# Weighted values between the second and the third score of an attention step

## What was changed

The call of the weighted values moves from after the fourth score to ahead of the third. The fillers keep their places between the scores. Nothing else changes.

```diff
                         scores(S, 1)
                     for kind, a in items[1:2]:
                         fill(S, kind, a)
+                    if S > 0 and win.attends or S == 0 and win.second:
+                        weighted_values(S)
                     if win.attends:
                         scores(S, 2)
                     for kind, a in items[2:3]:
                         fill(S, kind, a)
                     if win.attends:
                         scores(S, 3)
-                    if S > 0 and win.attends or S == 0 and win.second:
-                        weighted_values(S)
                     for kind, a in items[3:]:
                         fill(S, kind, a)
```

## The program it belongs to

```python
x = x + _L0_conv_ref(_gn(x), ...)   # attention, below
x = x + _L1_conv_ref(_gn(x), ...)   # clustering layer
...
q, k, v = (qkv[0], qkv[1], qkv[2])
attn = jnp.einsum('bhnd,bhmd->bhnm', q, k) * SCALE
attn = jax.nn.softmax(attn, axis=-1)
out = jnp.einsum('bhnm,bhmd->bhnd', attn, v)
```

## The kernel as it stood

| | us |
|---|---|
| median of 3 runs (4732.87 to 4739.38) | 4736.77 |
| profiled execution: time | 4732.58 |
| profiled execution: span | 4730.7 |
| PE busy (97% of the span) | 4592.4 |
| PE weight loads (54%) | 2567.8 |
| POOL busy (74%) | 3478.0 |
| DVE busy (70%) | 3311.3 |
| ACT busy (51%) | 2408.2 |

### Its profile

How to read it: one execution, slowest core, us unless ns; L and a number is a source line. 1 busy time by engine, 2 the same in 40 slices (tenths; PEclk the granted TensorE clock), 3 DMA queues, 4 the chain that set the end, 5 groups by cost and what they waited for, 6 DMA issues and landing times.

```text
span 4730.7 us, 68452 instructions
## 1 busy us (share of the span) xinstructions
PE 4592.4 (97%) x23417; PEld 2567.8 (54%) x23417; DVE 3311.3 (70%) x5753; ACT 2408.2 (51%) x4967; POOL 3478.0 (74%) x1538
## 2 busy tenths in 40 slices
PE   7999999999999999999999999999999999999997
PEld 3455555555555555555555555555555555555544
DVE  5877777676777767676776777677777676766773
ACT  2545455455554555545455554544545555455552
POOL 2877777777777777777777777777777777777771
PEclk9999999999999999999999999999999999999998
DMA  3221121212212121112211212112121221212100
GB/s 113 53 65 43 44 72 37 75 37 60 60 46 61 37 79 46 48 55 51 70 48 41 62 49 68 43 48 68 38 74 37 64 56 46 60 37 74 28 22 26
DMA packets 132265, 252.96 MB, mean 53 GB/s; under 512 B 36944, under 2 KB 41552, under 8 KB 131920
## 3 DMA queue, kind: packets, MB, share of 16 engines
q1 hardware_dynamic: 131920, 248.59, 19.6%
HBM read 70.72 MB, written 25.17 MB: 20 GB/s over the span
## 4 chain that ended last, share of the span: by engine, by line
PE 80%; DVE 15%; issue 3%; ACT 1%; POOL 1%; SPq 0%; DMA 0%; ACTq 0%; POOLq 0%; DVEq 0%
PE bank L507 13%; PE bank L735 13%; PE bank L720 12%; PE bank L514 11%; PE bank L520 6%; PE bank L669 6%; DVE mx L976 6%; PE bank L647 5%; PE bank L675 3%; PE bank L687 2%; PE bank L680 2%; PE bank L625 2%; DVE simm L1141 2%; DVE rden L1161 1%; DVE simm L1143 1%
## 5 line engine op out<-in xcount | busy, mean ns | idle before, releaser
L1278 POOL TENSOR_TENSOR psums<-psums,prob 128x1024 f32<-128x1024 f32 x1134 | 2681.2, 2387 | 358.3 <-ACT prob L893 343.1
L976 DVE TENSOR_REDUCE mx<-bank 128x1 f32<-128x512 f32 x3072 | 1983.1, 675 | 609.5 <-PE bank L507 587.5
L893 ACT ACTIVATE prob<-bank 128x512 f32<-128x512 f32 x3072 | 1620.4, 603 | 500.4 <-PE bank L720 493.7
L507 PE MATMUL bank<-ks,qs 96*128 96x512 f32 x3072 | 1372.2, 448 | 32.7 <-DVE mx L976 17.8
L720 PE MATMUL bank<-qs,ks 98*128 98x512 f32 x3072 | 1364.8, 445 | 7.9 <-ACT prob L893 6.1
L1278 POOL TENSOR_TENSOR psums<-prob 128x1024 f32<-128x1024 f32 x192 | 454.4, 2386 | 729.9 <-PE bank L625 656.8
L735 PE MATMUL bank<-prob,vt 128*32 128x512 f32 x6144 | 823.3, 608 | 0.0
L507 PEld LDWEIGHTS bank<-ks,qs 96*128 96x128 f32 x3072 | 586.8, 191 | 388.7 <-DVE mx L976 128.0
L720 PEld LDWEIGHTS bank<-qs,ks 98*128 98x128 f32 x3072 | 585.8, 191 | 288.2 <-issue 100.3
L514 PE MATMUL bank<-xn,wqkv 128*128 128x512 f32 x1152 | 553.5, 618 | 4.8 <-ACT xn L779 3.9
L514 PEld LDWEIGHTS bank<-xn,wqkv 128*128 128x128 f32 x1152 | 214.2, 194 | 285.5 <-issue 264.6
(11 more groups left out here) (115 smaller groups left out, 3500.4 us busy)
## 6 DMA issues: line engine op xcount, KB each, us to landing
ks<-kst SPq DMA_DIRECT2D x576, 128.0 KB, 2.3
qs<-qst SPq DMA_DIRECT2D x1152, 64.0 KB, 2.0
xc<-x SPq DMA_DIRECT2D x75, 512.0 KB, 3.3
xr<-x SPq DMA_DIRECT2D x96, 256.0 KB, 3.2
y<-xr SPq DMA_DIRECT2D x96, 256.0 KB, 2.3
qs<-nmp SPq DMA_DIRECT2D x192, 8.0 KB, 1.9
wqkv<-qkv_t SPq DMA_DIRECT2D x3, 576.0 KB, 8.5
xr<-x SPq DMA_DIRECT2D x3, 512.0 KB, 4.6
```

Of the source, the lines that this page charges most:

```text
L507: return mm(out, qs[0:96, half_buf, h, qt * P:qt * P + P], ks[0:96, buf, h, kh * 512:kh * 512 + 512], start=True, stop=True)
L893: nc.scalar.activation(prob[:, (2 * S + h // 2) % 6, (h % 2) * 512:(h % 2) * 512 + 512], score[(4 * S + h) % 3][:, :], ACT.Exp, scale=SCAL ...
L976: return v.tensor_reduce(mx[:, half, i, m % 2:m % 2 + 1], out[:, :], AX.X, ALU.max)
L1278: nc.gpsimd.tensor_tensor(psums[:, p, :], so_far, prob[:, (2 * S + p) % 6, :], ALU.add).then_inc(sum_done[p], 1)
```

## Expected

TensorE, busy for 97% of the span, was taken as the bound. 90 us saved less 35 lost gave 55 off, lowered to 45 for later arrivals at VectorE: 4692 us, range 4645 to 4740.

## Measured

New time over old: 1.0088, so slower.

The changed kernel takes 4776.96 us (median of 5 runs, 4772.86 to 4778.7) against 4732.87 (4731.0 to 4739.38) in the same runs: ratio 1.0088, 95% interval 1.0075 to 1.0102. It is 44 us slower.

What follows compares the result with a forecast made beforehand.

Steps and rivals of the forecast that it cites:

- a denominator follows narrow on narrow and now loses this: Denominators parted from the weighted values lose the shared narrow passage and an unhidden load: 0.25 us in some 140 steps, 35 us.
- a full-width filler pays for entry and exit at either position: Full-width fillers pay the unoverlapped narrow loads at entry and exit in the old and new position; no loss counted.
- 70 us on the fourth scores: Fourth score of a step: weighted values ahead of the third score give ScalarE's exponential about 1.0 us, saving 70 us.
- 20 us on third maximum tiles: Third maximum tile of a step: the weighted values' time ahead of the third score also serves VectorE, saving 20 us.
- The rival that was named: All 745 steps pay 0.15 us more, 112 us lost against 80 saved, time near 4770 us; chance of slower 0.15.

## Afterwards

### Why the prediction was wrong

Forecast were 4692 us, 45 less than before; the kernel became 44 us slower.

**The cause of the loss.** The weighted values are narrow matmuls, with weights of 32 columns (128*32 in the profile, where a score has 98*128), and so are the denominators and aggregations that used to follow them. The change put two scores and a maximum tile between the two, so that TensorE passes in and out of narrow work twice in such a step instead of once. With the weighted values put back in only the 183 such steps of 768, and left ahead of the third score in all others, the kernel took 4735.3 us against 4731.8 before and 4777 with the change; a middle window (one sample's attention, neither the first nor the last) fell at full clock from 289.9 to 287.80 us, the value before. With the new place in those 183 steps alone a window took 289.8 us: they bring 2.0 of the 2.1 us, about 30 us of the 44, and the clock most of the rest. With a denominator set directly ahead of the weighted values, which stayed ahead of the third score, it took 4725.9.

**Forecast: a denominator follows narrow on narrow and now loses this, an estimated 0.25 us in some 140 steps, 35 us.** The mechanism was right, and the sum too, the latter partly by luck. From the start of the weighted values to that of a denominator right behind them it was 0.88 us; parted, both pay in full, and the way from the second to the fourth maximum tile of such a step grew by 0.33 us (median). It is 183 steps, twelve in a middle window. With the new place in them alone they grew by 2.34 us a window at full clock (70.41 to 72.75): more steps at less each, 0.2 us, and 35 us over fifteen windows (fourteen middle ones and the last). In the changed kernel they grew by 3.27 us (to 73.68), 49 us over fifteen windows; the 0.9 more comes with the moves in other steps, for with the old place in the narrow steps alone they still stood 0.88 us above before. One narrow filler of a window has 32 rows instead of columns. It already stood 0.996 us behind the weighted values, as a full-width one does, and its step grew by 0.19 us all the same; that was not followed up.

**Forecast: a full-width filler pays for entry and exit at either position.** Right: with six full-width matmuls as filler the way from the second to the fourth maximum tile grew by 0.01 us, since the first score after the weighted values lost 0.1 us and the filler won it back.

**Forecast: with about 1.0 us of weighted values ahead of the third score, ScalarE and VectorE get that time, which saves 70 us on the fourth scores and 20 us on third maximum tiles.** This is the step that failed. With the new place in all steps but the 183 narrow ones the kernel took 4735.3 us against 4731.8: three quarters of the moves that were to win 90 us won nothing on balance. The waits for ScalarE were real, but taken too dear: 85 us of idle weight loads were read as time of the array. In the full-width stream a weight load of 0.19 us runs beside a matmul of 0.40, so the array loses only what sticks out. By the matmuls' start times the way from the third maximum tile to the fourth score was 0.268 us on average against 0.234 without a wait, about 26 us in 756 steps, and the change brought it to 0.236: 24 us won, not 70. The 20 us on third maximum tiles came about true: from the third score to that tile it was 0.261 us on average where 0.234 is usual, and after the change 0.342 where 0.339 is, about 18 us less waiting. Other gaps grew: the weighted values now start 0.344 us after the second maximum tile on average where 0.321 is usual, and the second score and the second maximum tile of a step follow what is ahead of them 0.005 and 0.010 us later. What was left in the 36 other steps of a middle window was 1.22 us (217.45 to 216.23), about 18 us over fifteen windows, in place of 90.

**Nothing was counted for the clock.** Half-clock stretches rose from 98.5 to 122.2 us, and a window with one of 3.4 us takes 1.7 us longer, so this is an estimated 12 us. It was no accident of one run: the mean granted clock was 0.986 to 0.988 in the five runs of the changed kernel and 0.989 to 0.991 in twenty of the kernel before. Why it falls more often stays open. With 49 lost in the narrow steps, 18 won in the others and 12 for the clock the sum is 43, against 44 measured.

**The rival that was named: if each of the 745 steps pays 0.15 us more, the time is near 4770.** The side was right and the time close, but by luck, for the reason was wrong: in the run with the old place only in narrow steps, the other 585 steps cost nothing on balance.

The Trainium skill, "TensorEngine Tiling (Array Packing)", section "Tiling Modes", under its key properties, says that a change of tiling mode drains TensorE. The traces agree and give the price here: about 0.32 us from the start of a full-width matmul to that of narrow ones, where it is 0.235 to another full-width one, and 0.996 us from the weighted values to a full-width matmul against 0.88 to another group of 32 columns.

### What to carry to other kernels

Where narrow matmuls and full-width ones share one stream, count the passages between them, not only the matmuls: moving a narrow group away from a narrow neighbour cost 0.2 to 0.3 us each time here, and putting a denominator side by side with the weighted values won it back, in either order. Before waits are added up as a gain, take the lost time from the start times of the matmuls; one entry of the idle time of weight loads held 643.7 us in a kernel that had become only 44 us slower. A moved block is worth judging step by step by what stands next to it: here a quarter of the steps made nearly all of the loss at full clock.

### What the runs showed of the hardware that was not expected

The granted clock of TensorE falls to half, 1.2 GHz, for stretches that mostly last 3.4 us, and a mere reordering changes how many there are: 98.5 us before, 122.2 changed, 71.2 with the new place in narrow steps alone. In the changed kernel, a stretch at full clock and the one after it (window, us, busy times, granted clock):

```profile
2486.90:2490.00 3.10, 2.94 (x39) 2.17 (x39) 2.71 (x6) 1.50 (x4) 1.56 (x1) 1.00 0.20 50
2491.00:2494.30 3.30, 3.30 (x6) 1.35 (x4) 0.00 (x0) 0.00 (x0) 0.00 (x0) 0.50 0.41 99
```

The clock record has the fall at 2490.9 us. The matmuls about there (start us, us, instruction):

```profile
2486.89 0.54 PE L694 MATMUL bank<-vt,simm 128*32 128x97 f32 x16
2487.36 0.37 PE L697 MATMUL bank<-vcx,cst 64*32 64x97 f32 x8
...
2488.08 0.44 PE L701 MATMUL bank<-cst,simm 128*128 128x128 f32 x2
2488.68 1.50 PE L680 MATMUL bank<-cst,sqt 128*128 128x8 f32 x12 [0.16 <-DVE mx L976]
2490.04 4.52 PE L514 MATMUL bank<-xn,wqkv 128*128 128x512 f32 x6
```

Before the fall TensorE ran an aggregation, a maximum tile, a transpose and twelve matmuls with a moving side of 8 columns; then the six matmuls of L514, which began at full clock, took 4.52 us. With the denominator beside the weighted values the same run of small matmuls was followed at full clock, and the six took 2.82:

```profile
2474.27 2.82 PE L517 MATMUL bank<-xn,wqkv 128*128 128x512 f32 x6
```

What decides between the two cases was not tried and stays open.
